# Own PSUM banks for the exponentiated scores and a new order of work in a gated cross-attention layer

**Profiler page.** One profiled execution on the slowest core, in us unless ns is written; L12 is line 12 of the kernel. 1 busy time (PEld: TensorE's weight loads), 2 busy tenths in 40 slices (PEclk: granted clock), 3 DMA queues, 4 the chain that ended last, 5 costly groups with the idle time before them and its releaser, 6 DMA issues.

```text
span 2663.9 us, 62132 instructions
## 1 busy us (share of the span) xinstructions
PE 2493.8 (94%) x18696; PEld 1976.4 (74%) x18696; DVE 2048.4 (77%) x4792; ACT 1304.3 (49%) x2826; POOL 1058.8 (40%) x1173
## 2 busy tenths in 40 slices
PE   4999999999999579999999996899999999999998
PEld 3788888888888456666666664677777777777776
DVE  6788888888886178888888884688778888788885
ACT  2444444544444134444444442466665666656665
POOL 4354544545444356555555540222222222232222
PEclk7999999999999799999999998899999999999999
DMA  5645555455553177766666672454444544445442
GB/s 158 173 134 154 146 141 150 134 160 144 146 142 91 41 209 212 202 195 187 189 195 192 195 201 67 128 133 127 131 129 133 135 123 132 128 132 140 124 124 65
DMA packets 266445, 388.91 MB, mean 146 GB/s; under 512 B 76457, under 2 KB 226625, under 8 KB 254081
## 3 DMA queue, kind: packets, MB, share of 16 engines
q1 hardware_dynamic: 231952, 296.70, 39.7%
q0 software_dynamic: 28672, 86.28, 11.7%
q10 hardware_dynamic: 5744, 4.98, 0.6%
HBM read 218.51 MB, written 166.20 MB: 144 GB/s over the span
## 4 chain that ended last, share of the span: by engine, by line
PE 86%; issue 4%; DVE 4%; ACT 3%; DMA 2%; POOL 2%; SPq 0%; ACTq 0%; DVEq 0%; POOLq 0%
PE dense L1441 25%; PE score L1441 22%; PE work L1441 18%; PE o_ps L1441 11%; PE work L1453 3%; PE work L1677 2%; PE work L1589 2%; PE dense L1677 1%; DVE by_layer L1134 1%; DVE top L1089 1%; ACT probs L790 1%; ACT att_t L807 1%; ACT att_n L822 1%; ACT shift_t L812 1%; PE dense L1453 0%
## 5 line engine op out<-in xcount | busy, mean ns | idle before, releaser
L1089 DVE TENSOR_REDUCE top<-score 128x4 f32<-128x480 f32 (+1 forms) x1024 | 661.5, 670 | 258.3 <-PE score L1441 253.2
L1441 PE MATMUL score<-k_stack,q_stack 96*128 96x240 f32 (+1 forms) x1536 | 484.0, 392 | 7.6 <-DMA k_stack<-k_d 4.3
L1441 PE MATMUL dense<-parts_w,turned_parts 128*128 128x512 f32 (+1 forms) x1920 | 488.1, 377 | 0.0
L1441 PE MATMUL score<-q_stack,k_stack 100*120 100x256 f32 (+1 forms) x2048 | 431.5, 314 | 6.2 <-DVE top L1089 2.2
L790 ACT ACTIVATE probs<-score 120x512 f32<-120x512 f32 (+1 forms) x512 | 291.3, 597 | 192.7 <-PE score L1441 181.6
L1441 PEld LDWEIGHTS score<-q_stack,k_stack 100*120 100x120 f32 (+1 forms) x2048 | 318.5, 186 | 71.5 <-issue 19.2
L1441 PEld LDWEIGHTS score<-k_stack,q_stack 96*128 96x128 f32 x1536 | 297.6, 195 | 77.1 <-issue 25.1
L1441 PEld LDWEIGHTS dense<-parts_w,turned_parts 128*128 128x128 f32 x1920 | 318.9, 190 | 38.1
L1441 PE MATMUL dense<-turned_parts,parts_w 128*128 128x256 f32 x2304 | 310.2, 287 | 7.8 <-POOL turned_parts L549 7.8
L1441 PEld LDWEIGHTS dense<-turned_parts,parts_w 128*128 128x128 f32 x2304 | 287.1, 191 | 8.6 <-POOL turned_parts L549 8.6
L631 POOL TENSOR_TENSOR rstd<-var_eps,neg_half 128x2 f32<-128x2 f32 x96 | 83.3, 868 | 378.3 <-DVE var_eps L1052 378.3
(11 more groups left out here) (165 smaller groups left out, 4645.5 us busy)
## 6 DMA issues: line engine op xcount, KB each, us to landing
q_d<-qhl SPq DMA_DIRECT2D x288, 256.0 KB, 3.5
q_stack<-q_d SPq DMA_DIRECT2D x96, 768.0 KB, 5.8
k_d<-khl SPq DMA_DIRECT2D x96, 256.0 KB, 2.2
k_stack<-k_d SPq DMA_DIRECT2D x64, 384.0 KB, 8.0
k_d<-khl SPq DMA_DIRECT2D x192, 120.0 KB, 3.7
k_stack<-k_d SPq DMA_DIRECT2D x128, 180.0 KB, 6.1
x_d<-y SPq DMA_DIRECT2D x64, 256.0 KB, 2.2
x_in<-x_d POOLq DMA_DIRECT2D x64, 256.0 KB, 3.8
```

The costliest lines, as they stand in the source:

```text
L1089: dve.tensor_reduce(top[:, t, heads * j:heads * (j + 1)], score[:, u % 2, 0:heads * keys].rearrange("p (h k) -> p h k", h=heads), AX.X, AL ...
L1441: return pe.matmul(dst, lhs, rhs, start=start, stop=stop, skip_group_check=True)
```

**Timings so far.**

| what | value |
|---|---|
| median of 3 runs | 2666.33 us (2664.84 to 2667.25) |
| profiled execution, its own time | 2665.61 us |
| its span | 2663.9 us |
| TensorE (PE) busy in the span | 2493.8 us, 94% |
| VectorE (DVE) busy | 2048.4 us, 77% |
| ScalarE (ACT) busy | 1304.3 us, 49% |
| GpSimd (POOL) busy | 1058.8 us, 40% |
| second layer | about 940 to 1640 us of the span |
| its moved bytes, 1100 to 1400 us | 194 GB/s mean |

**Computes.**

```python
x = x + tanh(g_ffn[0]) * _L0_ffn_ref(_layernorm(x), ...)            # applied at the head of the second layer
x = x + tanh(g_xattn[1]) * _L1_xattn_ref(_layernorm(x), ctx, ctx, group_prob, mask, ...)

def _L1_xattn_ref(query, key_in, value, group_prob, mask, ...):
    q, k, v = split_heads(query @ wq + bq), split_heads(key_in @ wk + bk), split_heads(value @ wv + bv)
    logits = einsum('bhqd,bhkd->bhqk', q, k) / sqrt(dh)
    logits = logits + ((1.0 - mask) * -1e9)[:, None]
    attn = softmax(logits, axis=-1) * group_prob[:, None]
    out = einsum('bhqk,bhkd->bhqd', attn, v)
    return merge_heads(out) @ wo + bo
```

**Patch.**

`score` is left to the row-maximum products; the scores for the exponentials go to the two banks `dense`, which the second layer did not use. The waits of `tops` and `second` are each on their own readers. VectorE's normalisation in this layer goes: GpSimd computes the root and an offset (minus mean times root), and ScalarE makes the normalised rows with scale and bias. The order of the step is rewritten on TensorE, VectorE, ScalarE and GpSimd; GpSimd loads the context before the residual sum, the next rows earlier and the group matrix and mask later in its program.

```diff
 def spread_root(L, p):                       # GpSimd
     pool.wait_ge(var_ready.sem, var_ready.at(L, p))
+    if L == 1:
+        pool.sem_inc(passed, 1)
+        pool.wait_ge(xn_ready.sem, xn_ready.at(1, p - 1))
+        pool.sem_inc(passed, 1)
+        pool.tensor_scalar(less[:], mv[:, :, 0], -1.0, None, ALU.mult).then_inc(root_made.sem, 1)
+        pool.tensor_tensor(rstd[:], var_eps[:], neg_half[:], ALU.pow).then_inc(root_made.sem, 1)
+        pool.wait_ge(root_made.sem, root_made.at(1, p))
+        pool.tensor_tensor(shift_x[:], less[:], rstd[:], ALU.mult).then_inc(rstd_ready.sem, 1)
+        return
...
 def second_layer(slot, m, n, l, r, p, ahead):   # GpSimd, conditions left out
     before_tanh(p)
     gated_previous(p)
+    load_ctx(1, p)
+    after_tanh(p)
     rows_mask(1, n)
-    after_tanh(p)
-    spread_root(1, p)
-    load_ctx(1, p)
+    load_x(1, ahead)
     keys_mask(1, 1 - slot, n)
+    spread_root(1, p)
+    load_residual(1, m)
+    load_group(1 - slot, n)
     load_mask(1, p)
-    load_residual(1, m)
-    load_x(1, ahead)
-    load_group(1 - slot, n)
...
+def normalised(p):                            # ScalarE, last of its step
+    act.wait_ge(rstd_ready.sem, rstd_ready.at(1, p))
+    act.wait_ge(xt_made.sem, xt_made.at(1, p - 1))
+    for t in range(QT):
+        ins = act.activation(xn[:, t, :], x2[:, t, :], ACT.Identity, bias=shift_x[:, t:t + 1],
+                             scale=rstd[:, t:t + 1])
+    ins.then_inc(xn_ready.sem, 1)
...
 def tops(L, slot, m, u, l=None):              # TensorE
+    if L == 1:
+        pe.wait_ge(tops_read.sem, tops_read.at(1, m, u - 1) if u > 1 else tops_read.at(1, m - 1, NU[1] + u - 1))
-    if u < 2 or u in (half, half + 1) and l is not None:
+    elif u < 2 or u in (half, half + 1) and l is not None:
...
 def second(L, slot, m, u, before):            # TensorE; writes dense instead of score where L == 1
+    if L == 1:
+        pe.wait_ge(probs_ready.sem,
+                   probs_ready.at(1, m, u - 1) if u > 1 else probs_ready.at(1, m - 1, NU[1] + u - 1))
-    if i < 2 and before is not None:
+    elif i < 2 and before is not None:
```

More of the change, by code:

```diff
@@ L152, in flamingo_block @@
         rstd = sb("rstd", [P, QT])
+        less = sb("less", [P, QT])
+        shift_x = sb("shift_x", [P, QT])
         stats1 = sb("stats1", [P, QT, 6])
@@ L268, in flamingo_block @@
         xn_ready = signal("xn_ready", 1, 1, 1)
+        root_made = signal("root_made", 0, 2, 0)
         mask_q_ready = signal("mask_q_ready", 1, 1, 0)
@@ L654, in second_layer @@
                     gated_previous(p)
+                    load_ctx(1, p)
+                    after_tanh(p)
                 if n is not None:
                     rows_mask(1, n)
-                if p is not None:
-                    after_tanh(p)
-                    spread_root(1, p)
-                    load_ctx(1, p)
+                if ahead is not None:
+                    load_x(1, ahead)
                 if n is not None:
@@ L663, in second_layer @@
                 if p is not None:
-                    load_mask(1, p)
+                    spread_root(1, p)
                 if m is not None:
                     load_residual(1, m)
-                if ahead is not None:
-                    load_x(1, ahead)
                 if n is not None:
                     load_group(1 - slot, n)
+                if p is not None:
+                    load_mask(1, p)
             def third_layer(slot, m, n, l, r, p, ahead):
@@ L778, in exponential @@
             def exponential(L, m, u):
+                banks = dense if L == 1 else score
                 at = prob_tile(L, u)[0:KQ[L], :]
@@ L789, in exponential @@
                     act.wait_ge(pv_made.sem, pv_made.at(L, m - 1, NU[L] + u - NPR[L] + 1))
-                act.activation(at, score[0:KQ[L], u % 2, :], ACT.Exp, scale=SCALE).then_inc(probs_ready.sem, 1)
+                act.activation(at, banks[0:KQ[L], u % 2, :], ACT.Exp, scale=SCALE).then_inc(probs_ready.sem, 1)
             def rows_turned(L, n):
@@ L864, in second_layer @@
             def second_layer(slot, m, n, l, r, p):
[L865 to L868, removed]
                 if l is not None:
@@ L871, in second_layer @@
                     exponential(1, l, 5)
+                if n is not None:
+                    rows_turned(1, n)
+                if l is not None:
+                    attended_half(1, l, 0)
+                    exponential(1, l, 6)
+                if n is not None:
+                    high(1, n, q_made, qh_ready, qhl, 1, "bq", S)
+                if l is not None:
+                    exponential(1, l, 7)
+                if n is not None:
+                    high(1, n, k_made, kh_ready, khl, 0, "bk", S2)
                 if m is not None:
                     shift_half_turned(1, m, 0)
-                if l is not None:
-                    exponential(1, l, 6)
-                if m is not None:
                     move_half(1, slot, m, 0)
-                if l is not None:
-                    exponential(1, l, 7)
                 if p is not None:
@@ L882, in second_layer @@
                 if l is not None:
-                    attended_half(1, l, 0)
                     attended_half(1, l, 1)
@@ L888, in second_layer @@
                     shift_half_turned(1, m, 1)
+                    move_half(1, slot, m, 1)
                 if l is not None:
@@ L893, in second_layer @@
                     exponential(1, m, 3)
-                    move_half(1, slot, m, 1)
+                if p is not None:
+                    normalised(p)
             def gate_exponential(n):
@@ L1177, in normalised @@
                 dve.wait_ge(xt_made.sem, xt_made.at(L, p - 1))
-                normal(xn, x2 if L == 1 else x_in, mv, rstd).then_inc(xn_ready.sem, 1)
+                normal(xn, x_in, mv, rstd).then_inc(xn_ready.sem, 1)
             def cell_rows(r):
@@ L1244, in second_layer @@
                     maximum(1, m, 1)
[L1245 to L1250, removed]
                 if l is not None:
@@ L1253, in second_layer @@
                     group(1 - slot, l, 5)
-                if n is not None:
-                    keys_low(1, n)
+                if m is not None:
+                    maximum(1, m, 2)
+                    maximum(1, m, 3)
                 if l is not None:
@@ L1258, in second_layer @@
                 if m is not None:
-                    maximum(1, m, 4)
+                    shift_half(1, m, 0)
+                if n is not None:
+                    queries_low(1, n)
                 if l is not None:
                     group(1 - slot, l, 7)
+                if m is not None:
+                    maximum(1, m, 4)
+                if n is not None:
+                    keys_low(1, n)
                 if m is not None:
@@ L1271, in second_layer @@
                     attended(1, l, tiles=(1,))
-                if p is not None:
-                    stats_of(1, p)
                 if m is not None:
@@ L1277, in second_layer @@
                 if p is not None:
-                    normalised(1, p)
+                    stats_of(1, p)
+                if m is not None:
+                    group(slot, m, 2)
+                    group(slot, m, 3)
                 if n is not None:
@@ L1282, in second_layer @@
                     add_bias(1, l)
-                if m is not None:
-                    group(slot, m, 2)
-                if l is not None:
                     add_rows(1, l)
-                if m is not None:
-                    group(slot, m, 3)
             def expert(slot, m, pair):
@@ L1600, in stacked @@
                 j, kt = unit(L, u)
+                banks = dense if L == 1 else score
                 for par in range(2):
-                    ins = mm(score[0:kq, u % 2, par * S:(par + 1) * S],
+                    ins = mm(banks[0:kq, u % 2, par * S:(par + 1) * S],
                              k_stack[0:SHIFTED, slot, par, j * KN[L] + kt * P:j * KN[L] + kt * P + kq], q_stack[0:SHIFTED, slot, j, :],
@@ L1607, in masked @@
             def masked(slot, u):
-                return mm(score[0:S2, u % 2, :].rearrange("p (a q) -> p a q", a=2), identb[0:S2, 0:S2],
+                return mm(dense[0:S2, u % 2, :].rearrange("p (a q) -> p a q", a=2), identb[0:S2, 0:S2],
                           mask_k[0:S2, slot, :].unsqueeze(1).to_broadcast([S2, 2, S]), start=False, stop=True)
@@ L1791, in second_layer @@
             def second_layer(slot, m, n, l, r, p):
+                if l is not None:
+                    second(1, 1 - slot, l, 4, m)
+                    products(1, 1 - slot, l, 2)
+                if m is not None:
+                    tops(1, slot, m, 0, l)
+                    tops(1, slot, m, 1, l)
+                if l is not None:
+                    second(1, 1 - slot, l, 5, m)
                 if n is not None:
@@ L1794, in second_layer @@
                 if m is not None:
-                    tops(1, slot, m, 0, l)
```

(26 more changed lines are left out.)

**Outcome.** Change in run time: +0.8%.

| | before | after |
|---|---|---|
| median | 2666.21 us (4 runs) | 2687.85 us (2684.03 to 2690.62, 4 runs) |
| ratio after / before, 95% interval | | 1.008 [1.0068, 1.0093] |
| profiled execution, its own time | 2665.61 us | 2685.12 us |
| its span | 2663.9 us | 2683.1 us |
| PE busy | 2493.8 us, 94% | 2479.3 us, 92% |

What follows compares the result with a forecast made beforehand. TensorE was taken to bound the second layer, with 1.1 us a batch of idle time to gain; the path through memory would leave 0.8 us, so 31 x 0.8 = 25 us off 2666 gives 2641 us, range 2618 to 2670.

Steps and rivals of the forecast that it cites:

- the relief of VectorE: Second layer: VectorE loses the normalisation, ScalarE and GpSimd take it up and stay far from full; no size given.
- the 0.8 us a batch: Second layer: gain left per batch once the path through memory nearly binds; 31 x 0.8 = 25 us.
- TensorE sets the pace: Second layer: TensorE busy 95.02 us of 100; its idle share bounds the gain at 5%, 1.1 us a batch, somewhat more.
- the alternation of waits: Second layer: row-maximum products wait for a 0.60 us exponential to empty a shared bank; two own banks end this.
- The way through memory: Second layer: key stack lands 6.0 us after issue, slack 3 us or so; later key projection makes this nearly binding.
- The strongest way to the other side: Second layer: row loads stretch stack loads some 2 us beyond the slack; batch 22.3 us, total 2682 us; slower 0.15.

**Why the prediction was wrong.**

The prediction said 2641 us, faster by 25 us; the kernel took 2687.85 us against 2666.2 us, slower by 0.8%. Two of its steps failed: the relief of VectorE, which was given no price for the GpSimd operations that its work would now run beside, and the 0.8 us a batch, from which a small transfer was left out.

**The main cause of the measured slowdown** is a collision of VectorE and GpSimd at the head of the second layer. The new order puts VectorE's product of probabilities and group matrix, which reads two SBUF tensors, beside GpSimd's operations. In six batches GpSimd also has a subtraction for the third layer's weights (2.38 us, 1.3 in the last), with a sum of 1.28 us behind it. In one such batch the product took 3.57 us instead of 0.68 and TensorE waited 2.0 us; over the head TensorE waited 14.9 us for row maxima and for the queries' low part, VectorE work that stands behind these products, and its granted clock was 0.83 from 1020 to 1040 us, 1.00 before. The first seven batches took 24.0 us each against 22.0 before, 14.5 us in all. With that subtraction cut to 8 columns these waits were 2.5 us, the seven batches took 22.0 us each and the new kernel 2672.5 us, 15.3 us less; the old one took 2663.3 us, only 3.0 less. Of the 21.6 us of slowdown this interaction is thus some 12 to 15 (15.3, or 12.3 with the old order's 3.0 taken off). It needs TensorE's new order too: with the first two row maxima put ahead in TensorE's step the seven batches took 22.7 us each, though the subtraction still met these products in all six batches.

Point by point:

- *TensorE sets the pace and has at most 5% of idle time to give back.* Right for the kernel before, and as a bound. The lowest steady batch in any run was 20.93 us against 21.44 before.
- *Own banks take away the alternation of waits, and this and the order are worth 0.8 us a batch.* The mechanism exists, its size was wrong. The old order with own banks alone took 2662.6 us, 5.1 us less, and its steady batch stayed at 21.41 us, the layer at 763.3 us against 763.9: the exponential had held TensorE by 0.3 us a batch, and a wait for the row maxima (4.1 us in 19 batches) came nearly in its place. What the new order brings by itself, without own banks, was not tried.
- *VectorE is relieved of the normalisation, ScalarE and GpSimd have room.* This step failed. The prediction priced nothing here. VectorE lost 1.3 us a batch of normalisation and gained as much of blocked time: the eight group products of a batch rose from 0.77 to 0.94 us each in the steady stretch, 1.4 us together, and from 0.79 to 1.18 us at the head, 3.1 us together. Room was read from busy shares; with whom an operation shares its time was not looked at. In the steady stretch this did not set the batch: with GpSimd's subtraction and residual sums left out the group products were free (0.88 us at most), and the batch grew to 22.85 us. The move of the normalisation was not tried by itself.
- *The way through memory becomes nearly binding, by the key and query stacks.* Half right. Once the row maxima of the next batch were put ahead in TensorE's step, the stacks did set the batch, at 20.93 us, close to the 21.0 that the prediction implies. The closeness is in part luck: it took 0.8 us off 21.8 us, read from one batch, where the mean was 21.44, so the gain was 0.5 us. But in the kernel as changed another transfer comes first, which the prediction left out: the 16 KB move of the second half of the shift. It is issued some 3 us behind the first of 1.1 MB of stack loads, landed 5.0 us later, and the new order wants it first thing in the step. That wait, 1.1 us a batch, took the steady gain: 21.60 us a batch. With the maxima ahead of it the kernel took 2665.1 us, 22.7 us less; in the traces the layer took 26 us less, 9 of them in the head and the rest behind it.
- *The strongest way to the other side: row loads stretch the stack loads by 2 us, a batch takes 22.3 us, 2682 us.* Near in time by luck, not in its course. The stacks landed in 6.3 us instead of 6.0. What the row loads did stretch, by a little, was the move: with the row loads issued some 4 us later it landed in 5.0 us instead of 5.4 on average, and the kernel took 2667.4 us, 20.4 us less. And the loss was not a steady 0.5 us a batch but 2 us in each of seven batches.

The three edits of the new kernel brought 15, 23 and 20 us. They overlap and were not tried together, so they can't be added. The filling of the pipeline, from the last batch of the first layer to the first of the second, is 6.6 us longer than before and stayed so, 5 to 7 us longer, in every run with the new order; the chain of waits has a move of the shift there of 6.70 us at 961.14 us, but no run isolated this part, and its cause stays open.

**What to carry to other kernels.**

Before an order is changed, look at what each two-input VectorE operation will run beside on GpSimd, also in the few iterations that carry extra work: a job that was harmless beside row maxima from PSUM cost 2 us a batch beside products of SBUF. When everything moves earlier, list every small transfer that the new first instruction of a step needs, with its issue and the loads in flight at that moment; 16 KB took 5.0 us here where the loads of 1.1 MB issued ahead of it took some 6. A wait at the head of a step can be covered by work that doesn't need the transfer.

**What the runs showed of the hardware.**

- A VectorE product of two SBUF tensors did not slip in between two GpSimd operations that followed each other: it lasted from 1070.72 to 1074.29 us, through 2.38 and 1.28 us of GpSimd and 0.55 us more (GpSimd's spans are rough in these traces). With GpSimd's large operations cut to a few columns, none of 103 such products lasted over 0.88 us; before, the longest lasted 3.60 us.
- Leaving GpSimd work out made the kernel slower by 28 us (2715.6 against 2687.9 us). A row load was issued just ahead of the move of the shift instead of 0.9 us behind it, and in one batch the move landed in 6.16 us instead of 5.02; that the one causes the other was not isolated.
- A move of 16 KB took 2.73 us at the layer's start (955.59 us) and 4.5 to 6.5 us among the stack loads of the steady batches. The Trainium skill (DMA: Bandwidth & Descriptors, "Queues, rings and completion order") says that a DMA's completion signal lands only after every earlier write from the same DMA engine, across its queues. In the steady stretch the loads of the key stack, issued at 1215.69 us, land in 6.3 us (median), at about 1222 us, and the move, issued at 1218.32, at 1223.34. That is in line with the rule, and no run here tells it from a share of bandwidth.
- TensorE's clock followed waits of 2 to 3 us: granted 1.00 in the steady stretch with waits for the move of 1.1 us on average, 0.95 where these waits were 2.2 us on average. Behind one of 2.7 us, sixteen products took 1.58 us instead of 1.00, partly at the lower of the two levels (1.2 GHz instead of 2.4).
